# Routing tables from per-tile counts, slot rows gathered four tiles ahead, and a reordered second layer

**Profile.** How to read it: one execution, slowest core, us unless ns; L and a number is a source line. 1 busy time by engine, 2 the same in 40 slices (tenths; PEclk the granted TensorE clock), 3 DMA queues, 4 the chain that set the end, 5 groups by cost and what they waited for, 6 DMA issues and landing times.

```text
span 1013.9 us, 21232 instructions
## 1 busy us (share of the span) xinstructions
PE 889.5 (88%) x7910; PEld 575.3 (57%) x7911; DVE 762.2 (75%) x1135; ACT 263.9 (26%) x473; POOL 267.2 (26%) x363
## 2 busy tenths in 40 slices
PE   4789999999999999999998649999999389999997
PEld 1466566656665665556555526666656356665553
DVE  5688888888889888988887665565564467777773
ACT  1112111211121112111211003444444144444442
POOL 2011101110111111110101174465560344444431
PEclk9799999999999999999999859999999599999999
DMA  6011101110111100000000514445433222222210
GB/s 219 18 47 63 63 12 50 62 62 25 37 62 62 35 27 31 31 21 10 21 11 2 183 53 118 141 128 171 136 131 120 76 84 83 83 83 83 83 62 32
DMA packets 32296, 71.46 MB, mean 70 GB/s; under 512 B 6160, under 2 KB 6288, under 8 KB 32016
## 3 DMA queue, kind: packets, MB, share of 16 engines
q1 hardware_dynamic: 25568, 50.15, 13.9%
q0 software_dynamic: 6400, 20.98, 7.3%
q10 hardware_dynamic: 304, 0.01, 0.0%
HBM read 50.14 MB, written 20.97 MB: 70 GB/s over the span
## 4 chain that ended last, share of the span: by engine, by line
PE 46%; DVE 22%; POOL 13%; issue 10%; DMA 5%; DVEq 1%; ACT 1%; POOLq 1%; SPq 0%; ACTq 0%
PE ps L1094 44%; POOL rstd L399 4%; DVE w_exp L758 4%; DVE w_exp L728 3%; DMA work<-x_rows,cols 3%; DVE stats L689 3%; DVE X L1008 2%; PE ps L1098 2%; POOL veps L396 2%; POOL work L460 2%; POOL w_exp L482 2%; DVE w_exp L1019 2%; POOL cols L457 1%; DMA w_exp<-y_slots,cols 1%; DVE X L768 1%
## 5 line engine op out<-in xcount | busy, mean ns | idle before, releaser
L1094 PE MATMUL ps<-w_exp,work 128*32 128x256 f32 (+1 forms) x1504 | 208.1, 411 | 15.0 <-DVE w_exp L728 8.2
L758 DVE TENSOR_TENSOR w_exp<-ps,work 128x1024 f32<-128x1024 f32 x128 | 152.8, 1218 | 31.7 <-PE ps L1094 31.6
L1094 PEld LDWEIGHTS ps<-w_exp,work 128*32 128x32 f32 (+1 forms) x1504 | 115.8, 138 | 101.9 <-issue 44.8
L728 DVE TENSOR_TENSOR w_exp<-work 128x1024 f32<-128x1024 f32 (+1 forms) x96 | 146.5, 1569 | 5.2 <-ACT work L530 5.2
L1094 PE MATMUL ps<-w_exp,w_att 64*64 64x256 f32 (+1 forms) x2080 | 142.8, 391 | 2.1 <-ACT w_exp L663 0.7
L396 POOL TENSOR_SCALAR veps<-mv 128x1 f32<-128x1 f32 x64 | 26.9, 420 | 424.3 <-DVE mv L694 423.9
L1094 PEld LDWEIGHTS ps<-work,w_shared 128*128 128x128 f32 x1024 | 119.3, 195 | 12.8 <-issue 12.7
L1094 PE MATMUL ps<-work,w_shared 128*128 128x128 f32 x1024 | 125.2, 282 | 0.0
L1094 PE MATMUL ps<-work 32*128 32x256 f32 (+1 forms) x1156 | 92.8, 392 | 28.2 <-DVE w_exp L758 24.0
L1094 PE MATMUL ps<-w_exp 64*64 64x64 f32 (+1 forms) x1152 | 111.2, 271 | 3.8 <-DVE w_exp L1019 1.6
L1094 PEld LDWEIGHTS ps<-w_exp,w_att 64*64 64x64 f32 (+1 forms) x2080 | 77.9, 135 | 51.0 <-issue 21.9
(11 more groups left out here) (145 smaller groups left out, 1035.7 us busy)
## 6 DMA issues: line engine op xcount, KB each, us to landing
y_slots<-work SPq DMA_DIRECT2D x48, 256.0 KB, 2.9
ctx_t<-in_ctx SPq DMA_DIRECT2D x32, 256.0 KB, 3.0
w_exp<-in_w_gu SPq DMA_DIRECT2D x16, 512.0 KB, 3.7
X<-in_x SPq DMA_DIRECT2D x16, 256.0 KB, 3.9
w_exp<-in_w_dn SPq DMA_DIRECT2D x16, 256.0 KB, 4.2
x_rows<-work SPq DMA_DIRECT2D x16, 256.0 KB, 2.0
out<-w_exp SPq DMA_DIRECT2D x16, 256.0 KB, 2.0
w_shared<-in_w_sgu SPq DMA_DIRECT2D x1, 2048.0 KB, 9.4
```

Source lines behind the costliest of these rows:

```text
L728: dve.tensor_tensor(zr[slot][:, at * T:(at + nw) * T].rearrange("p (w t) -> p w t", w=nw), q.unsqueeze(1).broadcast_to([P, nw, T]), window ...
L758: dve.tensor_tensor(half_slot(n).rearrange("p (w c t) -> p c w t", w=GW, c=4), ps[:, bank:bank + 2, :].rearrange("p b (h w t) -> p (b h) w ...
L1094: return pe.matmul(out, lhsT, rhs, start=start, stop=stop, **kw)
```

**Starting point.**

| what | value |
|---|---|
| time, median of 3 runs | 1017.73 us (1017.5 to 1017.84) |
| the profiled execution: its time | 1015.65 us |
| the profiled execution: its span | 1013.9 us |
| busy: TensorE, VectorE | 889.5 us (88%), 762.2 us (75%) |
| busy: ScalarE, GpSimd | 263.9 us (26%), 267.2 us (26%) |
| mean granted TensorE clock | 0.956 |

**Reference program.**

```python
# layer 0, feed-forward: shared expert plus the best 2 of 16 routed experts of each row
x2 = layernorm(x)
shared = (silu(x2 @ Wg.T) * (x2 @ Wu.T)) @ Wd.T
vals, idx = top_k(softmax(x2 @ gate_w.T), 2); vals = vals / vals.sum(-1)
x = x + tanh(g_ffn[0]) * (shared + sum_k vals[k] * expert[idx[k]](x2))
# layer 1: channel attention (8 heads of 64 positions, 64 channels), then a linear map
q, k, v = proj(layernorm(x)), proj(ctx), proj(ctx)      # per sequence, 64 x 512
p = softmax(q_h @ k_h.T * scale)                        # 64 x 64 per head
x = x + tanh(g_xattn[1]) * proj_o(p @ v_h)
x = x + tanh(g_ffn[1]) * (layernorm(x) @ W4.T + bias)   # W4 looked up from 4-bit codes
```

**Modification.**

1. Tables. GpSimd keeps a running count per expert while stage one goes (`count`); the ranks come from matmuls that add up in PSUM, most of them issued before the last tile's router, and the scan over the tiles is gone. Position and slot come from one product and one sum in place of two. The indicator matrices are made by 7 large VectorE instructions and one of GpSimd, in place of 48 small VectorE and 16 small GpSimd ones. The expert number of each slot, the combine weights and the last shared-expert result come after `ids`; the last tile's gating on VectorE comes behind the indicator matrices.
2. Gathers of stage three. Every tile has its own pair of buffers in `yg`, the row numbers are read straight from `slot_of`, and the gathers run four tiles ahead without a wait for `xn`.
3. Order of stage three. On VectorE `mix(i + 2)` goes between the subtraction and the sum of the softmax, its normalisation behind the softmax, and `finish_residual3` to the end of the turn. On TensorE the turn of `xf` moves behind the scores and is one tile later, and the loops of scores and weighted sums run over the heads outermost. ScalarE copies v before the gate of the attention's output. GpSimd does the root of `mix` first, then the gathers, then the root of the residual.

```diff
+            def count(i):
+                pool.wait_ge(s.routed, i + 1)
+                pool.wait_ge(s.counted, 2 * i + 1)
+                pool.tensor_tensor(counts[:, bass.ds(i + 1, 1), :], counts[:, bass.ds(i, 1), :],
+                                   onehot[:, bass.ds(i, 1), 0, :], ALU.add).then_inc(s.counted, 1)
...
             def gather(i):
+                n, u = divmod(i, 4)
                 for k in range(2):
-                    if later(i):
-                        pool.wait_ge(gathered, 16 * i)
-                        pool.wait_ge(s.xn_ready, i)
-                    pool.tensor_copy(cols[:, k:k + 1], slot_of[:, bass.ds(i, 1), k]).then_inc(s.y_col, 1)
...
+                    if n:
+                        pool.wait_ge(S_(f"rows{u}{k}_gathered"), 16 * n)
+                    pool.indirect_dma_start(out=yg[:, i, k, :], out_offset=None, in_=y_slots,
+                                            in_offset=bass.IndirectOffsetOnAxis(ap=slot_of[:, i, k:k + 1], axis=0)
...
             def turn3(i):      # GpSimd
+                if follows(i, 2):
+                    root()
+                if follows(i, 4):
+                    gather(i + 4)
                 if later(i):
                     root()
                     add_bias(i - 1)
-                if follows(i, 2):
-                    root()
-                if follows(i, 3):
-                    gather(i + 3)
...
-            link(dve.tensor_copy(scan[0][:, EXPERTS:], ps[:, 5, 0:n_rank]))
-            for n, d in enumerate((1, 2, 4, 8)):
...
+            link(dve.scalar_tensor_tensor(rank, first..., float(P), ps[:, 4, 0:n_rank]..., ALU.mult, ALU.add))
             link(dve.tensor_tensor(prod, onehot[:, :, :, :], rank..., ALU.mult))
             link(dve.tensor_reduce(pos, prod, AX.X, ALU.add))
-            link(dve.tensor_tensor(prod, onehot..., first..., ALU.mult))
-            link(dve.tensor_reduce(base, prod, AX.X, ALU.add))
...
+            def rows_of(g):
+                c = slice(8 * g, 8 * (g + 1))
+                dve.tensor_tensor(to_row[:, c, :], row_no.unsqueeze(1).broadcast_to([P, 8, P]),
+                                  rowf[:, c].unsqueeze(2).broadcast_to([P, 8, P]), ALU.is_equal).then_inc(s.to_row_ready, 1)
...
-            for c in range(2 * TILES):
-                dve.tensor_scalar(to_row[:, c, :], row_no16, rowf[:, c:c + 1], None, ALU.is_equal)...
-                if c not in POOL_CHOICES:
-                    dve.tensor_scalar(to_tile[:, c, :], slot_no16, base[:, c:c + 1], token[:, c // 2:c // 2 + 1], ...)
...
             def turn3(i, n, u):      # VectorE
                 dve.wait_ge(s.s3_done, i + 1)
                 dve.tensor_reduce(m3, s3v, AX.X, ALU.max)...
                 dve.tensor_tensor(d3v, s3v, per_head(m3), ALU.subtract).then_inc(s.d3_ready, 1)
-                if later(i):
-                    residual3(i - 1)
+                if follows(i, 2):
+                    mix(i + 2, n, u)
                 dve.wait_ge(s.e3_done, i + 1)
...
                 dve.tensor_tensor(d3v, d3v, per_head(r3), ALU.mult).then_inc(s.p3_ready, 1)
-                if later(i):
-                    finish_residual3(i - 1)
+                if follows(i, 2):
+                    finish_mix(i + 2)
+                if later(i):
+                    residual3(i - 1)
                 if follows(i, 1):
                     copy_qk(i + 1, 0)
                     copy_qk(i + 1, 1)
-                if follows(i, 2):
-                    mix(i + 2)
                 if later(i, 2):
                     finish(i - 2)
+                if later(i):
+                    finish_residual3(i - 1)
...
             def turn3(i):      # TensorE
                 scores(i)
+                if later(i, 2):
+                    turn_xf(i - 2)
                 if follows(i, 1):
                     q3(i + 1)
...
                 weighted(i)
-                if later(i):
-                    turn_xf(i - 1)
                 wo3(i)
```

More of the change, by code:

```diff
@@ L33 @@
 TURNS = SLOT_TILES // UNROLL
-POOL_CHOICES = tuple(range(1, 2 * TILES, 2))
 WL_BANKS = 0, 1, 6, 7
@@ L95, in build @@
         xo = sb("xo", [P, T])
+        counts = xo[:, 0:(TILES + 1) * EXPERTS].rearrange("p (i e) -> p i e", e=EXPERTS)
         onehot = sb("onehot", [P, TILES, 2, EXPERTS])
@@ L129, in build @@
         attended = used[1]
+        xo2 = w1(T)
         x2 = w1(T)
@@ L133, in build @@
         actT = w1(T)
+        xffn = w1(T)
         w_router = w1(TC * EXPERTS).rearrange("p (k e) -> p k e", k=TC)
@@ L162, in build @@
         cum = [w2(EXPERTS) for _ in range(2)]
-        scan = [w2((TILES + 1) * EXPERTS) for _ in range(2)]
         ntile = w2(EXPERTS)
@@ L180, in build @@
         low_bits = w2(1).bitcast(I32)
-        assert used[2] <= attended
-        to_row = work[:, used[2]:used[2] + TILES * P].bitcast(F16).rearrange("p (c r) -> p c r", r=P)
+        assert used[2] <= attended and used[1] + TILES * P <= WORK - 4 * T
+        to_row = work[:, used[1]:used[1] + TILES * P].bitcast(F16).rearrange("p (c r) -> p c r", r=P)
         xg = [w2(T) for _ in range(UNROLL)]
@@ L193, in build @@
         picked = w2s(4 * T).rearrange("p (o i) -> p o i", o=4)
-        to_tile = w2s(TILES * SLOT_TILES).bitcast(F16).rearrange("p (c s) -> p c s", s=SLOT_TILES)
+        to_tile = [t[:, 0:TILES * SLOT_TILES // 2].bitcast(F16).rearrange("p (c s) -> p c s", s=SLOT_TILES) for t in (xn, ctx_t)]
         bits = picked.rearrange("p o i -> p (o i)").bitcast(I32).rearrange("p (b m n) -> p b m n", b=4, n=8)
@@ L200, in build @@
         wlT = w3(4 * T).rearrange("p (k o) -> p k o", k=4)
-        yg = [w3(T) for _ in range(2)]
+        yg = w3(TILES * 2 * T).rearrange("p (i k t) -> p i k t", i=TILES, k=2)
         qT = w3(T)
@@ L242, in build @@
                 S[f"{name}{u}"] = sem(f"{name}{u}")
+        for u in range(4):
+            for k in range(2):
+                S[f"rows{u}{k}_gathered"] = sem(f"rows{u}{k}_gathered")
         s = type("Sems", (), S)
@@ L266, in half_slot, with token_of @@
             return zr[slot][:, h * (SLOT // 2):(h + 1) * (SLOT // 2)]
+        def token_of(h):
+            return token[:, h * 8:(h + 1) * 8].unsqueeze(2).unsqueeze(3).broadcast_to([P, TILES // 2, 2, SLOT_TILES])
         N_FIRST = 2 + 2 + 1
@@ L333, in _ @@
                 load_expert(e, s.late_loaded)
+            sp.wait_ge(s.ids_ready, 1)
+            sp.dma_start(ctx_t[:, :], c_rows[0:P, :]).then_inc(s.ctx_loaded, 16)
             with sp.Fori(0, TURNS) as it:
@@ L404, in add_ffn @@
                                    ALU.add).then_inc(s.ffn_added, 1)
+            def count(i):
[3 more added lines that the diff above has]
+                                   onehot[:, bass.ds(i, 1), 0, :], ALU.add).then_inc(s.counted, 1)
+                pool.wait_ge(s.r_link, R_LINKS * (i + 1))
+                pool.wait_ge(s.counted, 2 * i + 2)
+                pool.tensor_tensor(counts[:, bass.ds(i + 1, 1), :], counts[:, bass.ds(i + 1, 1), :],
+                                   onehot[:, bass.ds(i, 1), 1, :], ALU.add).then_inc(s.counted, 1)
             def turn(i, before2=True, before=True, after=True):
@@ L413, in turn @@
                     add_ffn(i - 2)
+                if before:
+                    count(i - 1)
             root()
@@ L438, in _ @@
                                pattern=[[1, P]], channel_multiplier=-1).then_inc(s.tri_ready, 1)
+            pool.memset(wl, 0.0).then_inc(s.added, 1)
             root()
             add_ffn(TILES - 2)
-            pool.wait_ge(s.slots_ready, 1)
-            add_ffn(TILES - 1)
-            pool.wait_ge(s.ffn_added, TILES)
+            pool.wait_ge(s.p_to_tile_ready, 1)
+            pool.tensor_tensor(to_tile[1].rearrange("p (i k) s -> p i k s", k=2), to_tile[1].rearrange("p (i k) s -> p i k s", k=2),
+                               token_of(1), ALU.mult).then_inc(s.p_to_tile_ready, 1)
+            pool.wait_ge(s.ids_ready, 1)
             pool.wait_ge(s.x2_stored, 16 * TILES)
[L446 to L450, removed]
+            pool.wait_ge(s.u_done, TILES)
             def gather_slots(it):
@@ L464, in _ @@
             gather_slots(0)
+            add_ffn(TILES - 1)
             with pool.Fori(1, TURNS) as it:
@@ L472, in gather @@
             def gather(i):
+                n, u = divmod(i, 4)
                 for k in range(2):
-                    gathered = (s.y1_gathered, s.y2_gathered)[k]
-                    if later(i):
-                        pool.wait_ge(gathered, 16 * i)
-                        pool.wait_ge(s.xn_ready, i)
-                    pool.tensor_copy(cols[:, k:k + 1], slot_of[:, bass.ds(i, 1), k]).then_inc(s.y_col, 1)
[L480 to L484, removed]
+                    if n:
+                        pool.wait_ge(S_(f"rows{u}{k}_gathered"), 16 * n)
+                    pool.indirect_dma_start(out=yg[:, i, k, :], out_offset=None, in_=y_slots,
+                                            in_offset=bass.IndirectOffsetOnAxis(ap=slot_of[:, i, k:k + 1], axis=0)
```

(158 more changed lines are left out.)

26 lines of the change are left out of this document (6 added, 20 removed).

**Predicted.** The prediction saw three separate bounds: VectorE's table chain, the second tile's gather wait, and the VectorE-GpSimd loop in steady turns. Gains of 14 + 7 + 2 less 0.5 in the drain made 22.5 us, so 995 us, range 985 to 1004.

**After the run.** The kernel now needs 4.6% less time.

| | before | after |
|---|---|---|
| median | 1017.62 us (4 runs, 1015.43 to 1017.84) | 970.3 us (4 runs, 969.02 to 976.56) |
| ratio, 95% interval | | 0.9544 (0.9501 to 0.9587) |
| profiled execution: time, span | 1015.65, 1013.9 us | 976.56, 974.7 us |
| busy: TensorE, VectorE | 889.5, 762.2 us | 860.3, 753.9 us |
| GpSimd busy | 267.2 us | 259.0 us |

The profiled execution of after is the longest of its runs, so its trace shows 39.2 of the 46 us: 12.8 us up to the first addition of layer 1, 6.6 us from there to the fourth softmax, and 19.8 us behind it.

The account below looks back on a forecast made before the run.

Parts of the forecast that it names:

- the loop over VectorE and GpSimd: Layer 1's steady turns: said to set the 12.4 us turn, with TensorE idle only 0.87 us of it, waiting for xn.
- In the steady turns I expect little.: Layer 1's steady attention turns: a gain of 0.15 us a turn, 2 us in all.
- The reason given for little gain: Layer 1's steady turns: TensorE's 0.87 us wait for xn goes, but a wait for ScalarE's copy and a later softmax offset it.
- The first gather about 14 us earlier: Tables on VectorE before the experts: the shortened 25.3 us chain and earlier ranks bring the first gather about 14 us forward.
- the read-out: VectorE's reading of the ranks: their matmul no longer queues behind all of the last gate matmuls, estimated at 3 us.
- The experts follow it unchanged: Experts after the first gather: they start earlier with it, about 14 us, and otherwise run as before.
- The first attention turn then starts about 7 us earlier: Start of layer 1: separate gather buffers remove most of a 10.8 us delay between tile mixes, gaining about 7 us.
- The two rows of VectorE under this term: Start of layer 1: read as the first and second tiles' mixes, beginning 10.8 us apart.
- the wait that the prediction saw: Start of layer 1: the second tile's gather waits for the first tile's normalised rows, its mix beginning 10.8 us later.
- The drain: End of the kernel, after the steady turns: a loss of 0.5 us.
- The strongest way to the other side: Steady turns: later softmax and uncovered wait add 1.8 us to each of 15, ending near 1022 us; slower had chance 0.04.
- The uncovered wait for ScalarE's copy: TensorE in steady turns: moving the xf turn exposes a wait ahead of the output projection; no separate size given.

**Why the prediction was wrong.**

The main cause of the measured outcome is the steady turn of layer 1, which fell from 12.41 to 10.59 us where the prediction gave it 0.15 us: the new loop order shortened two groups of small matmuls on TensorE from 1.54 to 0.69 us each, and the loop over VectorE and GpSimd no longer held the turn. Of the 39.2 us that the traces show, 12.8 us came before the first addition of layer 1 (forecast: 14), 6.6 us in its first turns (forecast: 7), and 19.8 us behind the fourth softmax (forecast: 1.5). The shorter turn takes two things at once, and neither alone shortens it by more than 0.2 us:

| kernel | turn | first addition to fourth softmax maximum | ratio to before |
|---|---|---|---|
| before | 12.41 us | 51.2 us | 1 |
| heads-outermost loops alone | 12.41 us | 51.1 us | 0.9973 |
| tables alone | 12.41 us | 51.4 us | 0.9833 |
| full change, loops put back | 12.21 us | 52.4 us | 0.9858 |
| tables, early gathers, loops; orders as before | 11.66 us | 45.5 us | 0.9728 |
| full change | 10.59 us | 44.6 us | 0.9544 |

- "In the steady turns I expect little." This is the step that failed, and in one place: the prediction took TensorE's work in a turn as unchanged, and never priced the order of its loops. With heads innermost, four neighbouring matmuls use the same quarter of the array (64 input partitions, 64 output partitions); with heads outermost every neighbour uses another, and all four take turns. A group of 32 instructions went from 1.54 to 0.69 us and its weight loads from 1.40 to 0.56 us, twice a turn: 1.7 us. With two quarters taking turns, which differ only in the input half or only in the output half, a group took 0.98 us (with the input half, the block of PSUM that is written alternates too, and no run tells the two apart). The Trainium skill says, in "TensorEngine Tiling (Array Packing)", section Key Properties, that different tiles can execute weight loads and matmuls in parallel. The three lengths agree with it; that the program's order decides how much of it comes about is what these runs add.
- The reason given for little gain, that TensorE has almost no idle time to give once the loop over VectorE and GpSimd is broken up, was right. With the loops put back the turn was 12.21 us, 0.20 us shorter than before against the 0.15 forecast, and VectorE waited 1.88 us a turn for the scores (0.26 us in the full change).
- That the old turn was set by the loop over VectorE and GpSimd was right too: with only the loops changed, TensorE saved 1.7 us a turn, most of its waits for the normalised rows grew from 0.87 to 2.54 us, and the turn stayed at 12.41 us. Early gathers together with the loops gave 11.66 us. The new orders on the engines, with which GpSimd's square root runs under the softmax and VectorE no longer stands 1.3 us for it, gave the last 1.07 us; which of these orders gave it was not tested one by one.
- "The first gather about 14 us earlier": from the end of stage one's last output projection to the first slot column it took 40.1 us before and 28.1 us after, so 12.1 us. Of that the read-out came 1.8 us earlier, where the prediction estimated 3 us, and the chain behind it went from 25.3 to 15.0 us. "The experts follow it unchanged" was not quite so: the tables alone saved 17 us by the ratio (0.0167 x 1017.62), because the experts' first matmul came another 2 us sooner after the first slot column (GpSimd had the first three gathers out in 6.6 us in place of 8.6) and because of some 2 us that vary between runs.
- "The first attention turn then starts about 7 us earlier": the first softmax came 5.0 us sooner after the first addition, but that alone was no gain in time, and that the first turns gave 6.6 us in the end was luck. With the loops put back they took 52.4 us, more than the 51.2 us of before; only with the short groups did they take 44.6 us. The early turns run at a slow TensorE clock:

```profile
779.77 2.08 PE L1113 MATMUL ps<-w_att,xn 128*128 128x128 f32 x8 [10.77 <-DVE xn L720]
783.91 2.57 PE L1113 MATMUL ps<-w_exp 64*64 64x64 f32 x32 [2.07 <-DVE w_exp L1032]
...
806.17 2.56 PE L1113 MATMUL ps<-w_exp 64*64 64x64 f32 x32 [0.79 <-ACT w_exp L673]
```

```profile
787.39 1.13 PE L1113 MATMUL ps<-w_exp 64*64 64x64 f32 x32 [2.07 <-DVE w_exp L1032]
```

  The first three rows are of the kernel with the loops put back, the last is of the full change. With the loops put back the granted clock was 0.50 (1.2 GHz) between 775 and 790 us, after TensorE had stood still for 10.8 us, and 0.59 between 805 and 820 us, behind a wait of 2.98 us. A group of 32 took 2.57 us there, against 1.13 us with the short groups, so the loop order is worth 1.4 us a group in that stretch in place of 0.85. That this is what ate the earlier start is argued from these rows; no run held the clock. The two rows of VectorE under this term, at 802.66 and 813.44 us, were also misnamed: they belong to the second and third tile. From the first tile's additions to the second's it was 800.68 - 791.29 = 9.4 us before and 783.11 - 778.53 = 4.6 us after, so the wait that the prediction saw was real.
- The drain was forecast 0.5 us longer. With the loops put back it gave away more: from the fourth maximum to the end is 169.65 us, although 12 turns of 0.20 us less were in it. Two kernels with the old layer 1 took 169.9 us (tables alone) and 171.4 us (before), so the loss is between 0.7 and 2.1 us.
- The strongest way to the other side, a longer turn from the later softmax, did not happen: TensorE waits 0.20 us a turn for it. The uncovered wait for ScalarE's copy, 0.72 us, is there as forecast.

So with the loops left alone the kernel is at 0.9858, or 1003 us, above the forecast of 995: the tables gave 17 us, and the rest of the change to layer 1 gave nothing (the kernel with the tables alone, at 0.9833, is no slower). The forecast missed on the other side by the price of the loop order: from first addition to the end, the traces show 222.05 us with the loops put back and 196.2 us after, 26 us, and the ratios 32 us.

**What to carry to other kernels.**

Price every part of a diff, also one that only permutes a loop: where matmuls use a part of the array, their order can decide how long a group takes (1.54 or 0.69 us here), and the length of one such group stands in the timeline. Before a loop between engines is broken up, add up each engine's own work in a turn; the turn cannot fall below the largest (here it stopped at 12.21 us with 0.86 us of waits left on TensorE), and shortening that engine pays only together with the break. Then look which engine is next: after the change VectorE waits only 0.26 us a turn for the scores, so as an estimate a still faster TensorE alone would gain about that much a turn and no more. Gains at the start of a stage are to be counted a few turns later, when the granted clock is back at full speed (here from the fourth turn on).

**What the runs showed of the hardware.**

Single-precision matmuls of 64 x 64 take, for 32 instructions (16 matmuls) at full clock, 1.54 us when four neighbours share a quarter of the array, 0.98 us when two quarters that differ only in the input half or only in the output half take turns, and 0.69 us when all four take turns. The weight loads shrink with them, from 1.40 over 0.84 to 0.56 us. At half clock the longest and the shortest of these groups took 2.57 and 1.13 us.

Work taken from an engine that waits can lower its clock: with the loops alone reordered, TensorE's wait grew from 0.87 us in every turn to 2.54 us in five turns of seven, and the granted clock between 850 and 930 us fell from 1.00 to 0.94. Behind three of the five long waits the projection took about 2.1 us against 1.16. Since the turn was set elsewhere, it stayed at 12.41 us.
